# Reordering the head of a two-layer graph attention kernel: row statistics, transposes, bias scalar, first projection

## What was changed

The row statistics of the first graph are aggregated with one operation per tile (`bn_aggr`) in place of six operations on moments per half. ScalarE takes two tiles of the first graph instead of one: it subtracts the mean as soon as that is known, and multiplies by the reciprocal deviation in a second operation. TensorE transposes between the two blocks of M0 instead of after both, and makes the second bias column ahead of the transposes. The scalar of the biases (bq . bk) is summed over the partitions as two fp32r columns instead of one fp32 column; its two parts are added where the column of row scores is written. The first projection runs by row blocks of M0 (index q), each as soon as its own block of M0 and of the transposed rows is there.

```diff
-            def variance1_half(half, tiles):
-                variance(st1[:, tiles], mom1[:, :, tiles], ve1[:, tiles], stats1, 2 * half + 2, moments1, 4 * half, var1_half)
+            def row_statistics1(half, tiles):
+                for t in range(tiles.start, tiles.stop):
+                    stats(first, t)
+                for t in range(tiles.start, tiles.stop):
+                    dve.wait_ge(stats1, 2 * half + 1 + t - tiles.start)
+                    nc.vector.bn_aggr(mean_var1[:, t], st1[:, t]).then_inc(mean_var1_ready, 1)
+                dve.wait_ge(mean_var1_ready, 2 * half + 2)
+                nc.vector.tensor_scalar(ve1[:, tiles], mean_var1[:, tiles, 1], LN_EPS, None, ALU.add
+                                        ).then_inc(var1_half, 1)
+                nc.vector.tensor_scalar(neg_mean1[:, tiles], mean_var1[:, tiles, 0], -1.0, None, ALU.mult
+                                        ).then_inc(neg_mean1_ready, 1)
...
-            normalise1(first, TILES1[3])
-            for k in range(KD):
+            def centre_first(t, half):
+                act.wait_ge(neg_mean1_ready, half + 1)
+                nc.scalar.activation(xn[:, t], x_in[0][:, t], ACT.Identity, bias=neg_mean1[:, t:t + 1]
+                                     ).then_inc(xc_ready, 1)
+
+            def scale_first(t, half):
+                act.wait_ge(rstd1_half, half + 1)
+                act.wait_ge(xc_ready, half + 1)
+                nc.scalar.activation(xn[:, t], xn[:, t], ACT.Copy, scale=rstd1[:, t:t + 1]).then_inc(xn_by_act, 1)
+
+            def M0_high(k):
                 act.wait_ge(m0_psum, k + 1)
                 nc.scalar.activation(M0h[:, k], ps[:, BANK_M0 + k, 0:D], ACT.Identity).then_inc(m0h_ready, 1)
+
+            for half, t in enumerate(ACT_TILES1):
+                centre_first(t, half)
+                scale_first(t, half)
+            M0_high(0)
             hT_high(first, 0)
             hT_high(first, 1)
+            M0_high(1)
...
             for half, part in enumerate(HALVES):
-                tiles = X_PARTS[part]
                 dve.wait_ge(x_landed[0][part], DMA)
-                for t in range(tiles.start, tiles.stop):
-                    stats(first, t)
-                variance1_half(half, tiles)
-                nc.vector.tensor_scalar(mean1[:, tiles], mom1[:, 0, tiles], 0.5, None, ALU.mult).then_inc(mean1_ready, 1)
-            dve.wait_ge(rstd1_half, 1)
-            dve.wait_ge(mean1_ready, 2)
-            normalise_first(TILES1[0])
-            normalise_first(TILES1[1])
...
-            normalise_first(TILES1[2])
+                row_statistics1(half, X_PARTS[part])
+            for half, t in enumerate(DVE_TILES1):
+                dve.wait_ge(rstd1_half, half + 1)
+                dve.wait_ge(neg_mean1_ready, half + 1)
+                normalise_first(t)
...
+            M0_block(0)
+            score_bias(1)
             pe.wait_ge(const_ready, 3)
             transpose_first_h()
-            score_bias(1)
-            pe.wait_ge(bqbk_ready, 2)
-            nc.tensor.matmul(ps[:, BANK_BIAS, KD:KD + 1], ones[:], bqbk_col[:], start=True, stop=True
+            M0_block(1)
+            pe.wait_ge(bqbk_ready, 4)
+            nc.tensor.matmul(ps[:, BANK_BIAS, KD:KD + 2], ones[:].bitcast(F32R), bqbk_parts[:], start=True, stop=True
                              ).then_inc(bias_psum, 1)
...
+            def project_first_s():
+                (hh, hl), bank = hT[0], BANK_SPROJ[0]
+                for q in range(KD):
+                    pe.wait_ge(hTh_ready, q + 1)
+                    pe.wait_ge(m0_ready, q + 1)
+                    for k in range(KD):
+                        cols = slice(k * P, (k + 1) * P)
+                        accumulate(ps[:, bank + k], [(M0h[:, q, cols], hh[:, q]), (M0l[:, q, cols], hh[:, q])],
+                                   begins=q == 0, ends=False)
+                pe.wait_ge(hTl_ready, 2)
+                for k in range(KD):
+                    cols = slice(k * P, (k + 1) * P)
+                    accumulate(ps[:, bank + k], [(M0h[:, q, cols], hl[:, q]) for q in range(KD)], begins=False
+                               ).then_inc(sT_psum, 1)
```

More of the change, by code:

```diff
@@ L89, in graph_layers_kernel @@
         bqbk_1, bqbk_col = sb("bqbk_1", [P, 1]), sb("bqbk_col", [P, 1])
+        bqbk_parts = sb("bqbk_parts", [P, 2], F32R)
         wvT_sb, wqkT_sb, wv1_sb = sb("wvT_sb", [P, KD, D]), sb("wqkT_sb", [P, 2 * KD, D]), sb("wv1_sb", [P, KD, D])
@@ L96, in graph_layers_kernel @@
         W1h, W1l = sb("W1h", [P, KD, D], F32R), sb("W1l", [P, KD, D], F32R)
-        bias_cols = sb("bias_cols", [P, KD + 1])
-        sbias, bqbk = bias_cols[:, 0:KD], bias_cols[:, KD:KD + 1]
+        bias_cols = sb("bias_cols", [P, KD + 2])
+        sbias, bqbk_high, bqbk_low = bias_cols[:, 0:KD], bias_cols[:, KD:KD + 1], bias_cols[:, KD + 1:KD + 2]
         x_in = [sb(f"x_in{i}", [P, T, D]) for i in range(B)]
@@ L120, in graph_layers_kernel @@
         rstd1, rstd2 = sb("rstd1", [P, T]), sb("rstd2", [P, T])
-        mean1 = sb("mean1", [P, T])
+        mean_var1, neg_mean1 = sb("mean_var1", [P, T, 2]), sb("neg_mean1", [P, T])
         nmr1, nmr2 = sb("nmr1", [P, T]), sb("nmr2", [P, T])
@@ L148, in graph_layers_kernel @@
         var1_half, rstd1_half = sem("var1_half"), sem("rstd1_half")
-        rstd1_ready, nmr1_ready, mean1_ready = sem("rstd1_ready"), sem("nmr1_ready"), sem("mean1_ready")
+        rstd1_ready, nmr1_ready = sem("rstd1_ready"), sem("nmr1_ready")
+        mean_var1_ready, neg_mean1_ready, xc_ready = sem("mean_var1_ready"), sem("neg_mean1_ready"), sem("xc_ready")
         xn_by_dve, xn_by_act, xbv_ready = sem("xn_by_dve"), sem("xn_by_act"), sem("xbv_ready")
@@ L171, in graph_layers_kernel @@
         X_PARTS, HALVES, TILES1 = (slice(0, 2), slice(2, 4)), (1, 0), (2, 3, 0, 1)
-        DVE_XN1 = T - 1
+        DVE_XN1 = T // 2
+        DVE_TILES1, ACT_TILES1 = TILES1[0::2], TILES1[1::2]
         ACT_XN2 = T // 2
@@ L266, in normalise1 @@
             def normalise1(n, t):
-                act.wait_ge(nmr1_ready, n.count(1, 1))
+                act.wait_ge(nmr1_ready, 1)
                 nc.scalar.activation(xn[:, t], x_in[n.number][:, t], ACT.Identity, bias=nmr1[:, t:t + 1],
@@ L409, in variance @@
                                                op0=ALU.mult, op1=ALU.add).then_inc(var_sem, 1)
-            def variance1_half(half, tiles):
-                variance(st1[:, tiles], mom1[:, :, tiles], ve1[:, tiles], stats1, 2 * half + 2, moments1, 4 * half, var1_half)
+            def row_statistics1(half, tiles):
[9 more added lines that the diff above has]
+                                        ).then_inc(neg_mean1_ready, 1)
             def variance1_second():
-                variance(st1[:], mom1[:], ve1[:], stats1, 2 * T, moments1, 8, var1)
+                variance(st1[:], mom1[:], ve1[:], stats1, 2 * T, moments1, 0, var1)
             def variance2(n):
@@ L457, in v_low @@
                                         ).then_inc(vl_ready, 1)
-                nc.vector.tensor_scalar(e_row[:, tiles], ps[:, banks, D], bqbk, None, ALU.add).then_inc(e_ready, 1)
+                nc.vector.tensor_scalar(e_row[:, tiles], ps[:, banks, D], bqbk_high, bqbk_low, ALU.add, ALU.add
+                                        ).then_inc(e_ready, 1)
             def weigh(n, t):
@@ L546, in normalise_first @@
             def normalise_first(t):
-                nc.vector.tensor_scalar(xn[:, t], x_in[0][:, t], mean1[:, t:t + 1], rstd1[:, t:t + 1],
-                                        ALU.subtract, ALU.mult).then_inc(xn_by_dve, 1)
+                nc.vector.tensor_scalar(xn[:, t], x_in[0][:, t], neg_mean1[:, t:t + 1], rstd1[:, t:t + 1],
+                                        ALU.add, ALU.mult).then_inc(xn_by_dve, 1)
             for half, part in enumerate(HALVES):
-                tiles = X_PARTS[part]
                 dve.wait_ge(x_landed[0][part], DMA)
-                for t in range(tiles.start, tiles.stop):
-                    stats(first, t)
-                variance1_half(half, tiles)
-                nc.vector.tensor_scalar(mean1[:, tiles], mom1[:, 0, tiles], 0.5, None, ALU.mult).then_inc(mean1_ready, 1)
-            dve.wait_ge(rstd1_half, 1)
-            dve.wait_ge(mean1_ready, 2)
-            normalise_first(TILES1[0])
-            normalise_first(TILES1[1])
[L561 to L564, removed]
-            normalise_first(TILES1[2])
+                row_statistics1(half, X_PARTS[part])
[3 more added lines that the diff above has]
+                normalise_first(t)
             dve.wait_ge(wq_landed, DMA)
@@ L571, in _, with M0_low @@
                                            in1=bqbk_1[:], op0=ALU.mult, op1=ALU.add).then_inc(bqbk_ready, 1)
-            for k in range(KD):
+            dve.wait_ge(bqbk_ready, 2)
+            nc.vector.tensor_copy(bqbk_parts[:, 0:1], bqbk_col[:]).then_inc(bqbk_ready, 1)
+            def M0_low(k):
                 dve.wait_ge(m0h_ready, k + 1)
@@ L575, in _ @@
```

(38 more changed lines are left out.)

## What the kernel has to compute

```python
# 16 graphs, N = 512 rows, D = 256
def _L0_gnn_ref(x, adj, Wq_w, Wq_b, Wk_w, Wk_b, Wv_w, Wv_b):
    query = jnp.einsum('bnd,od->bno', x, Wq_w) + Wq_b
    keyt = jnp.einsum('bnd,od->bno', x, Wk_w) + Wk_b
    value = jnp.einsum('bnd,od->bno', x, Wv_w) + Wv_b
    weight = adj * jnp.exp(jnp.einsum('bqd,bkd->bqk', query, keyt))
    weight = weight / jnp.sum(weight, axis=2, keepdims=True)
    return jnp.einsum('bqk,bkd->bqd', weight, value)
...
h = jnp.maximum(_layernorm(x, axis=-1), 0.0)
x = x + _L0_gnn_ref(h, adj, Wq_w, Wq_b, Wk_w, Wk_b, Wv_w, Wv_b)
h = jnp.maximum(_layernorm(x, axis=-1), 0.0)
x = x + _L1_gnn_ref(h, adj, nodemask, Wqk, Wv)
```

## Baseline

| what | before |
|---|---|
| time, median of 3 runs | 78.56 us (78.39 to 78.58) |
| profiled execution: time, span of its slowest core | 78.31 us, 76.5 us |
| spans of the 8 cores | 75.5 to 76.5 us |
| granted TensorE clock of the cores | 0.994 to 1.000 |
| TensorE (PE) busy | 72.1 us, 94% |
| VectorE (DVE) busy | 57.0 us, 74% |
| ScalarE (ACT) busy | 32.3 us, 42% |
| GpSimd (POOL) busy | 23.8 us, 31% |

### One profiled run, no edit

One profiled execution on the slowest core, in us unless ns is written; L12 is line 12 of the kernel. 1 busy time (PEld: TensorE's weight loads), 2 busy tenths in 40 slices (PEclk: granted clock), 3 DMA queues, 4 the chain that ended last, 5 costly groups with the idle time before them and its releaser, 6 DMA issues.

```text
span 76.5 us, 1223 instructions; the slowest of 8 cores (75.5 to 76.5 us)
## 1 busy us (share of the span) xinstructions
PE 72.1 (94%) x432; PEld 63.7 (83%) x432; DVE 57.0 (74%) x171; ACT 32.3 (42%) x62; POOL 23.8 (31%) x27
## 2 busy tenths in 40 slices
PE   4999999999899999999999999999999999999950
PEld 4997888996588899999978889998888788899940
DVE  0039869679899936999886999498988978984460
ACT  0600284658999709002569885000055051405400
POOL 4003400050299200000589999400600000126400
PEclk9999999999999999999999999999999999999999
DMA  0693089897899999900000000000000000000563
GB/s 0 194 218 140 4 242 278 285 358 142 74 152 341 293 366 412 402 21 9 0 0 0 4 0 0 0 0 0 0 0 9 0 0 0 0 4 0 206 224 118
DMA packets 3174, 8.60 MB, mean 112 GB/s; under 512 B 352, under 2 KB 992, under 8 KB 2784
## 3 DMA queue, kind: packets, MB, share of 16 engines
q1 hardware_dynamic: 2880, 8.00, 35.6%
q10 hardware_dynamic: 288, 0.52, 2.5%
HBM read 7.48 MB, written 1.05 MB: 111 GB/s over the span
## 4 chain that ended last, share of the span: by engine, by line
PE 69%; issue 10%; DMA 6%; DVE 4%; ACT 4%; POOL 2%; POOLq 0%
PE ps L674 65%; DMA x_in<-x 6%; PE ps L681 4%; ACT xn L268 3%; DVE st L395 2%; POOL rstd L216 1%; ACT vh L289 1%; POOL rstd L220 1%; DVE x L664 1%; DVE ve L408 0%; DVE mom L400 0%; DVE mom L405 0%; DVE nmr L422 0%; PE ps L846 0%; PE ps L842 0%
## 5 line engine op out<-in xcount | busy, mean ns | idle before, releaser
L216 POOL TENSOR_TENSOR rstd<-ve,neg_half 128x4 f32<-128x4 f32 x3 | 3.5, 1179 | 24.1 <-DVE ve L408 24.1
L232 POOL TENSOR_TENSOR adj_in<-adj_in,mask_all 128x512 f32<-128x512 f32 x8 | 10.1, 1297 | 1.0 <-DVE xn L428 1.0
L674 PE MATMUL ps<-vl,Ph 128*128 128x256 f32 x32 | 7.9, 281 | 0.0
L674 PE MATMUL ps<-vh,Ph 128*128 128x258 f32 x32 | 7.9, 282 | 0.0
L851 PE MATMUL ps<-ones 128*128 128x128 f32 x30 | 6.2, 391 | 1.1 <-POOL ones L239 1.0
L237 POOL TENSOR_TENSOR x<-sv,x 128x256 f32<-128x256 f32 x4 | 3.0, 744 | 13.6 <-ACT sv L320 13.5
L851 PEld LDWEIGHTS ps<-ones 128*128 128x128 f32 x30 | 5.8, 298 | 1.3 <-POOL ones L239 1.0
L395 DVE BATCH_NORM_STATS2 st<-x_in 128x6 f32<-128x256 f32 x8 | 2.9, 416 | 4.8 <-DMA x_in<-x 4.8
L674 PE MATMUL ps<-hTh,sTh 128*128 128x512 f32 x16 | 6.5, 405 | 0.0
L466 DVE TENSOR_TENSOR ps<-ps,adjT_in 128x512 f32<-128x512 f32 x8 | 5.4, 694 | 1.3 <-ACT ps L294 1.3
L674 PE MATMUL ps<-hTl,sTh 128*128 128x512 f32 x16 | 6.3, 396 | 0.0
(11 more groups left out here) (149 smaller groups left out, 201.6 us busy)
## 6 DMA issues: line engine op xcount, KB each, us to landing
adj_in<-adj SPq DMA_DIRECT2D x2, 1024.0 KB, 17.9
adjT_in<-adjT SPq DMA_DIRECT2D x2, 512.0 KB, 9.7
adjT_in<-adjT SPq DMA_DIRECT2D x1, 1024.0 KB, 18.1
x_in<-x SPq DMA_DIRECT2D x1, 512.0 KB, 6.4
wqkT_sb<-wqkT SPq DMA_DIRECT2D x1, 512.0 KB, 7.4
mask_all<-nodemask SPq DMA_DIRECT2D x2, 256.0 KB, 15.6
out<-x SPq DMA_DIRECT2D x2, 256.0 KB, 2.4
out<-x SPq DMA_DIRECT2D x4, 128.0 KB, 2.0
```

The source lines that it names most:

```text
L216: nc.gpsimd.tensor_tensor(rstd[:], ve[:], neg_half[:], ALU.pow).then_inc(rstd_sem, 1)
L232: nc.gpsimd.tensor_tensor(adj_t, adj_t, mask_all[n.number][:], ALU.mult).then_inc(adjm_ready, 1)
L674: mm = nc.tensor.matmul(out_ap, stationary, moving, start=begins and i == 0, stop=ends and i == len(pairs) - 1)
```

## On the chip

The edit cost 1.4% of the run time.

The changed kernel is slower: 79.85 us median against 78.55 us, ratio 1.0136 (95% interval 1.0099 to 1.0172), about 1.07 us. (The ratio leaves out slow executions, in which cores of one die showed a lower granted clock; the median takes them in.) The profiled execution took 79.23 us, with spans of 76.6 to 77.5 us on the eight cores against 75.5 to 76.5 us before.

A forecast was written before the change was run, and what follows sets the result against it. The bound was the start of TensorE's dense stretch, held through ScalarE and VectorE by the second graph's x; issuing it 0.2 us earlier gave 78.56 - 0.2 = 78.36 us. Predicted 78.38 us, range 78.05 to 78.75.

The forecast's parts named there:

- theory A: In the follow-up expectations: the shorter VectorE stream moves its code fetch, the 8 KB q14 packet, into the final stores, causing the loss.
- dense stretch: TensorE from about 21 us to the end; time moves only with its start, the second graph's transposes at 20.57 us.
- slow aggregations: VectorE's row statistics: one aggregation takes 0.37 us, kernel 78.95 us; slower by over 0.3% had chance 0.15.
- The row statistics: VectorE between statistics pairs: six small operations, 0.65 us, become four, 0.45 us; second graph's x is issued 0.2 us earlier.
- The feared case: An aggregation as long as a statistics operation (0.37 us): gap about 1.0 us, transfer 0.4 us later, kernel 78.95 us.
- the transfer of x: Second graph's x, issued at 7.68 us, held VectorE's statistics 0.66 us; issued 0.2 us earlier, the transposes follow 0.2 us earlier.
- The limit given for the reordered head: TensorE's head gains about 0.3 us at most; none passes the transposes at 20.57 unless second graph's x lands earlier.
- bias product: In TensorE's head: the change can gain its 0.36 us, less what the single-pass form still costs.
- idle time before the projection: In TensorE's head: 0.16 us of idle that the reordering can gain.

## Looking back

### Why the prediction was wrong

**The main cause.** The change was forecast to be 0.2 us faster and was about 1.07 us slower (ratio 1.0136). The loss does not come from the head that was rewritten. VectorE's stream became three instructions shorter, and with that an 8 KB packet on the instruction queue q14 moved from about 67.5 us, where nothing else was on the DMA engines, to about 72.5 us, among the final stores. There one issue of a store took 1.15 to 1.67 us instead of 0.33, and the end of every core moved. Two runs show it from both sides: the changed kernel with three idle VectorE memsets added took 77.94 us, ratio 0.9982 to the kernel before (0.9956 to 1.0007); the kernel before with three VectorE instructions fewer (two memsets moved to GpSimd, two merged), and nothing of the change, took 78.69 us, ratio 1.0087 (1.0058 to 1.0117). With the memsets added the packet was back at 67.11 to 67.52 us; with the instructions taken out it came at 71.60 to 72.90.

In the kernel before the packet costs nothing that shows: it takes 0.31 to 0.51 us with no other DMA packet beside it, and the store issues take 0.33 to 0.35 us. In the changed kernel it takes 1.53 to 2.03 us, beside the final stores, and the fifth store issue takes 1.15 to 1.67 us. That the packet fetches VectorE's code, as theory A in the expectations has it, is shown by no run. What the runs show is that it moves with the number of VectorE's instructions: three memsets more, and the small tile they write, brought it from 72.33 to 72.91 us back to 67.11 to 67.52 us.

**The step that failed.** "TensorE is dense, so the time moves only by what moves the start of that dense stretch." The dense stretch itself held: from the second graph's transposes to VectorE's last operation it was 53.55 to 53.63 us before and 53.60 to 53.64 after. But the path does not end there. What stands behind it, the stores, was taken as a constant, and it was not: from VectorE's last operation to the end of a core it went from 2.25 to 2.72 us to 3.05 to 3.51 us. The missing term of the sum is some 0.9 us in the mean of the cores, and no term of the head could show it. The forecast gave a slower kernel a chance of 0.15, but for another reason, slow aggregations. The page before did show two instruction queues (q8 and q14) with three packets each, 0.05 and 0.02 MB, which the forecast left out.

**The row statistics: right in size.** The forecast was that two aggregations and two scalar operations bring the issue of the second graph's x 0.2 us closer to the first statistics. It came 0.25 us closer (2.54 to 2.29 us); the two aggregations take 0.30 us together. The feared case, an aggregation as long as a statistics operation, did not come.

**What that was worth: half right.** The forecast let the transfer of x hold up the second graph's transposes. That is how it was on the profiled, slowest core before, where VectorE waited 0.66 us for x. Of the other seven cores one waited 0.12 us and six did not wait: there the statistics stood behind VectorE's own work, and an earlier transfer gives nothing. One core was read as if it were all eight. After the change one core still waited, 0.29 us.

**TensorE's head: right that little would get through.** The limit given for the reordered head (bias product, idle time before the projection) was 0.3 us. The distance from the first product to the projection fell by 0.30 to 0.40 us (3.89 to 3.99 us before, 3.59 after), of which the wait for M0's second block took back about 0.2 (2.87 to 3.10 us for the projection). As forecast, the second graph's transposes did not pass the rest on: they stayed at 12.5 to 12.7 us after the first product on seven cores. With both blocks of M0 put ahead of the transposes again (and the spare memsets kept) the kernel took 78.29 us against 77.94, so the split that causes this wait still pays. That run also shows that the head is slack only one way: with the projection 0.7 us later the transposes came 0.3 us later.

**What is left of the forecast.** With the packet out of the way, 0.9982 of 78.55 us is 78.41 us, beside the forecast of 78.38; but the interval takes in no change at all, so that gain isn't shown. Nor would it be the forecast's way: in that run too the transposes came 12.5 to 12.7 us after the first product on seven cores, as before the change, so the closeness of the two numbers is luck.

### What to carry to other kernels

When an engine's instruction count changes, look where the packets on the instruction queues land before and after, in every core, above all near the last stores: here an edit at the start of the program cost some 0.9 us at its end. If a result contradicts the rows of the part that was edited, compare the distance from the last compute operation to the end of the span first. A few spare instructions in idle time put the stream's length back, and tell such a shift from a real cost of the change (here three memsets, with which the changed kernel took 77.94 us).

### What was not expected of the hardware

- A shift of three instructions in VectorE's stream moved the packet by about 5 us, from between 67.0 and 68.0 us to between 72.3 and 72.9 us. The packet keeps a place beside VectorE's operations: in the kernel before and the two with three spare memsets (196 rows of VectorE in the trace) it starts 0.5 to 0.8 us before the end of VectorE's last accumulator read (`w_log`), on all 24 cores; in the changed kernel and in the kernel before with three instructions fewer (193 rows) it starts from 0.43 us before to 0.25 us after the start of the third of VectorE's last four operations (`x<-ps,soft,x`), on all 16. VectorE waits about half of the time between these two places (0.41, 0.56, 0.90 and 0.37 us in the profile before), so a few operations there are long in time. The place moves past more than three rows, though; why is not shown by these runs.
- The 8 KB packet takes 0.31 to 0.55 us alone (the three kernels with 196 rows) and 1.08 to 2.07 us beside the stores (the two with 193). In all 16 cores of these two the long issue ends 0.12 to 0.14 us after the packet does. It was not tried whether the packet holds up the store issue itself or both wait for the same thing.
- The landing of the first weights, wq, differs from core to core and run to run by up to 1.0 us (6.75 to 7.80 us in these two profiles; the first product starts at 6.94 to 7.84 us), more than all that the change moved in the head.
